# GpSimd's two rest parts first, then its quantisation steps in a row with two more of them; VectorE's scale steps in one unit

## The diff under test

GpSimd now does both low parts first and then steps 7, 10, 12, 13 and 14 of the quantisation, ahead of both residuals; steps 10 and 13 were VectorE's. VectorE's steps 3 to 6 stand together behind the maxima of unit 3, steps 8 and 9 in unit 7, step 11 in unit 9. Two increments of a new semaphore, on which nothing waits, stand ahead of GpSimd's two new steps.

```diff
-        quant = sem("quant")
+        quant, quant_begun = sem("quant"), sem("quant_begun")
...
-        Q_SLOTS = ((), (), (1, 2), (3, 4), (5,), (6,), (8,), (9, 10), (11,), (), (13,), ())
+        Q_SLOTS = ((), (), (1, 2), (3, 4, 5, 6), (), (), (), (8, 9), (), (11,), (), ())
...
                         pool.wait_ge(quant, n * Q_STEPS + k)
+                        if k in (10, 13):
+                            pool.sem_inc(quant_begun, 1)
                         if k == 7:
                             ins = pool.tensor_tensor(blocks(qt_x), blocks(qt_w), per_block(qt_i), ALU.mult)
+                        elif k == 10:
+                            ins = pool.tensor_scalar(qt_m[:], qt_m[:], 1.0, 1.5 * 2.0 ** 22, ALU.max, ALU.mult)
+                        elif k == 13:
+                            ins = pool.tensor_scalar(qt_y[:], qt_y[:], 6.0, -6.0, ALU.min, ALU.max)
                         elif k == 12:
...
                         if has_far:
                             lo_part(far, q_r, qp[1], q_mid, qp[2], q_lo)
+                            lo_part(far, k_r, kp[1], k_mid, kp[2], k_lo)
                         if has_now:
                             quantise(now.n, 7)
-                        if has_far:
-                            lo_part(far, k_r, kp[1], k_mid, kp[2], k_lo)
-                        if has_now:
+                            quantise(now.n, 10)
                             quantise(now.n, 12)
+                            quantise(now.n, 13)
+                            quantise(now.n, 14)
                         if has_old:
                             residual(old, 0)
-                        if has_now:
-                            quantise(now.n, 14)
-                        if has_old:
                             residual(old, 1)
...
                         elif k == 9:
                             ins = nc.vector.tensor_scalar(bits(qt_m), bits(qt_x), 0x7F800000, None, ALU.bitwise_and)
-                        elif k == 10:
-
-                            ins = nc.vector.tensor_scalar(qt_m[:], qt_m[:], 1.0, 1.5 * 2.0 ** 22, ALU.max, ALU.mult)
                         elif k == 11:
...
-                        elif k == 13:
-                            ins = nc.vector.tensor_scalar(qt_y[:], qt_y[:], 6.0, -6.0, ALU.min, ALU.max)
```

## What the kernel has to compute

```python
# x: (16, 256, 256); 16 heads, head size 16, latent size 64
k_eff = (Wdq.T @ Wuq.T @ Wuk); v_eff = (Wuv.T @ Wo.T)        # folded per head
c_kv = x @ Wdkv.T
q = x @ Wdq.T @ Wuq.T
scores = (q . k_eff) . c_kv / sqrt(16), causal mask
x = layernorm(x + softmax(scores) @ c_kv @ v_eff)

def quantize_to_mxfp4(w, bs=32):            # up: (256, 1024), down: (1024, 256)
    wb = w.reshape(K // bs, bs, N)
    amax = max(abs(wb), axis=1)
    scales = exp2(floor(log2(maximum(amax, 1e-30))) - 2)
    x = wb / scales
    q = sign(x) * FP4_GRID[digitize(abs(x), FP4_MIDS)]   # 0, .5, 1, 1.5, 2, 3, 4, 6
    return q, scales

x = layernorm(x + gelu(x @ (q_up * s_up) + up_bias) @ (q_dn * s_dn) + down_bias)
```

## The kernel as it stood

| what | value |
|---|---|
| median of 3 runs | 466.54 us (464.39 to 470.07) |
| the profiled execution's own time | 464.81 us |
| span of the profile | 463.1 us |
| TensorE (PE) busy | 400.0 us, 86% |
| VectorE (DVE) busy | 373.0 us, 81% |
| ScalarE (ACT) busy | 295.4 us, 64% |
| GpSimd (POOL) busy | 165.4 us, 36% |

### Its profile

The page is one execution under the profiler, slowest core; times in us unless marked ns, Lnnn a source line. Parts: engine busy times, 40 slices in busy tenths (PEclk is TensorE's granted clock), DMA queues, the critical chain, the costliest instruction groups (busy, mean ns, idle before and its releaser), DMA issues. The chain is left out here.

```text
span 463.1 us, 13482 instructions
## 1 busy us (share of the span) xinstructions
PE 400.0 (86%) x4917; PEld 314.6 (68%) x4917; DVE 373.0 (81%) x888; ACT 295.4 (64%) x535; POOL 165.4 (36%) x308
## 2 busy tenths in 40 slices
PE   6348989999999988998999989858999999999980
PEld 4226667776776766676676667436999888888870
DVE  3217889999999999999999998677656886786776
ACT  2213667787786777777678665645777666667650
POOL 8101214333432433333333241234007347347451
PEclk9657899999999999999999998886999999999995
DMA  6695545554545554554454450000000100110112
GB/s 114 147 245 149 147 136 159 140 145 117 159 131 136 140 156 121 142 139 129 128 149 140 108 137 26 4 2 1 1 1 0 47 27 21 45 45 0 47 45 92
DMA packets 47014, 44.25 MB, mean 96 GB/s; under 512 B 5378, under 2 KB 46602, under 8 KB 46960
## 3 DMA queue, kind: packets, MB, share of 16 engines
q1 hardware_dynamic: 45952, 42.42, 32.7%
q0 software_dynamic: 288, 0.42, 1.2%
q10 hardware_dynamic: 720, 0.66, 0.6%
HBM read 11.21 MB, written 4.19 MB: 33 GB/s over the span
## 5 line engine op out<-in xcount | busy, mean ns | idle before, releaser
L583 ACT ACTIVATE p<-bank 128x512 f32<-128x512 f32 x192 | 111.1, 603 | 60.1 <-PE bank L320 59.9
L805 DVE TENSOR_REDUCE nmax<-bank 128x4 f32<-128x512 f32 x192 | 129.1, 680 | 13.3 <-PE bank L320 11.7
L320 PE MATMUL bank<-k_stk,q_stk 103*128 103x128 bf16 x768 | 77.1, 225 | 4.8 <-DVE nmax L805 2.8
L320 PE MATMUL bank<-q_stk,k_stk 106*128 106x128 bf16 x768 | 75.1, 221 | 3.0 <-DMA q_stk<-nmT 3.0
L320 PE MATMUL bank<-p,v_sb 128*32 128x256 f32 (+1 forms) x1024 | 69.3, 343 | 0.1
L1239 DVE TENSOR_TENSOR h_lo<-h_f,h_hi 128x512 fp32r<-128x512 f32 x64 | 52.9, 835 | 19.9 <-ACT h_hi L1136 19.8
L1128 ACT ACTIVATE h_f<-bank,up_bias 128x512 f32<-128x512 f32 x64 | 44.1, 688 | 38.2 <-PE bank L1091 36.3
L1101 PE MATMUL bank<-w_q,h_hi 128*128 128x256 f32 x256 | 65.9, 291 | 0.7 <-DVE h_lo L1239 0.5
L1101 PE MATMUL bank<-w_q,h_lo 128*128 128x256 f32 x256 | 63.9, 280 | 0.0
L320 PEld LDWEIGHTS bank<-k_stk,q_stk 103*128 103x128 bf16 x768 | 46.6, 99 | 20.6 <-DVE nmax L805 5.1
L320 PEld LDWEIGHTS bank<-q_stk,k_stk 106*128 106x128 bf16 x768 | 51.4, 99 | 5.8 <-DMA q_stk<-nmT 3.6
(11 more groups left out here) (147 smaller groups left out, 719.3 us busy)
## 6 DMA issues: line engine op xcount, KB each, us to landing
q_stk<-q_part SPq DMA_DIRECT2D x96, 128.0 KB, 2.4
k_stk<-k_part SPq DMA_DIRECT2D x91, 128.0 KB, 2.4
x_in<-in_L_attn_x_dram SPq DMA_DIRECT2D x16, 256.0 KB, 3.5
xr<-in_L_attn_x_dram SPq DMA_DIRECT2D x16, 256.0 KB, 3.5
out_dram<-y SPq DMA_DIRECT2D x8, 512.0 KB, 3.0
cc<-cc_low SPq DMA_DIRECT2D x32, 64.0 KB, 2.0
w_raw<-in_L_ffn_up_kernel_dram SPq DMA_DIRECT2D x1, 1024.0 KB, 6.2
w_raw<-n_L_ffn_down_kernel_dram SPq DMA_DIRECT2D x1, 1024.0 KB, 7.5
```

The lines of the kernel that those rows point to most:

```text
L320: return nc.tensor.matmul(o, lhsT, rhs, start=start, stop=stop, **kw)
L583: nc.scalar.activation(dst, PS2[u % 2][:, :].rearrange("p (h q) -> p h q", h=G), ACT.Exp, scale=SCALE).then_inc(exp_done, 1)
L805: nc.vector.tensor_reduce(nmax[:, u % 3, h0:h0 + G], PS1[u % 2][:, :].rearrange("p (h k) -> p h k", h=G), axis=AX_X, op=ALU.max, negate=Tr ...
```

## A guess before measuring

VectorE and TensorE limit each other in the attention stage; with VectorE relieved by 1.5 us a batch, TensorE becomes the limit. Of at most 1.3 us, 0.7 over 15 batches gives 466.5 - 10.5 = 456 us, range 449.5 to 464.5.

## Timing with the edit

Slower: a run takes 1.1% more time than it did.

| | before | after |
|---|---|---|
| median, 9 runs each | 466.14 us (464.39 to 470.07) | 471.42 us (470.60 to 474.24) |
| span of the profile | 463.1 us | 472.5 us |
| VectorE busy in the span | 373.0 us | 361.9 us |
| GpSimd busy in the span | 165.4 us | 187.8 us |

The ratio after to before is 1.0108, with a 95% interval of 1.0085 to 1.0131: 1% slower, about 5 us. VectorE has less to do and the kernel takes longer. The profiled execution of the kernel after was the slowest of its nine (474.24 us), so the two spans lie further apart than the medians do.

A forecast was written before the change was run, and what follows sets the result against it.

The forecast's parts named there:

- steps 10 and 13: Quantisation steps in the attention stage; moving them off VectorE was to save 0.21 and 0.56 us a batch.
- 1.5 us a batch from VectorE: Attention stage: VectorE's net relief in a batch of 16.6 us, down to about 15.1 us.
- 0.7 us from the batch: Attention stage: the part of the possible 1.3 us a batch expected to be realised, over 15 batches 10.5 us.
- step 8: VectorE's quantisation step, read as held up by GpSimd's k operation; moved to a later unit, about 0.9 us more saved.
- the 1.3 us that TensorE's work left: Attention stage: the most that can come out of a batch once TensorE becomes the limit.
- The cap of 15.3 us a batch by TensorE's work: Attention stage: TensorE's work in a batch of 16.6 us is 15.3 us, so it becomes the limit.
- The added GpSimd steps fill gaps of its timeline: GpSimd, attention stage: only step 11 and the last transpose need the added steps, with over 0.5 us to spare.
- 0.7 us each: Cost to GpSimd of each added step, estimated from its operations of that size.
- about 0.15 us: VectorE's steps 3 to 6 as a chain of small operations: this much dearer in all than before.
- The other side: GpSimd's new row meets VectorE's small steps, each waiting about 1 us: small loss, 470 us; no chance of its own.
- the 6 in 100: Whole kernel: chance given to its being slower by over 2%.
- 42 in 100: Whole kernel: chance given to a time within 2% of the kernel before.

## Looking back

### Why the prediction was wrong

The main cause of the measured loss: in its new order GpSimd starts its first residual just ahead of the first cast of the maxima's split (VectorE takes the row maxima apart into bf16 parts), and VectorE's cast is held until the residual is done, 0.66 us in place of 0.18, in 14 of 16 batches and on the path to the next maxima. With only that residual moved behind the casts the kernel took 463.1 us in place of 471.4, and a batch in the steady middle of the attention stage 16.20 in place of 16.68 us. The second cause, nearly as large, is the row of four scale steps (steps 3 to 6 of the quantisation) ahead of the k rest part, VectorE's operation on the keys that TensorE waits for: with two of them put back in later units alone the kernel took 464.2 us. With both mended it took 457.7 us. The kernel before took 466.1.

Point by point:

- The forecast took 1.5 us a batch from VectorE and 0.7 us from the batch. Its parts came: the quantisation's steps 10 and 13 are gone from VectorE, and step 8 takes 0.28 us in place of 1.23. With both losses mended the steady batch fell from 16.5 to 15.85 us, 0.65 us, and the kernel to 457.7 us where 456 was forecast for the change. The forecast described a kernel that the change was not quite. The 0.7 itself was a choice within the 1.3 us that TensorE's work left, not worked out, and that it fits is partly luck.
- The cap of 15.3 us a batch by TensorE's work was not reached. With both losses mended TensorE was busy 15.0 of the 15.85 us, and at the border of a batch it still waited about 0.85 us for the maxima. In the middle of the batch it is VectorE that waits: after the change 17.0 us for TensorE between 60 and 280 us, before it 2.2.
- "The added GpSimd steps fill gaps of its timeline; only step 11 and the last transpose need them" is the step that failed. The question was asked for the consumers of the added steps, and there the answer was right: no steady batch shows VectorE waiting for them. The question wasn't asked for what stands behind them on GpSimd. Steps 12, 13 and 14 in a row, 0.73, 0.40 and 0.62 us, push the residual from about 1.7 us ahead of the cast to 0.1 us ahead of it. The two added steps were taken to cost GpSimd 0.7 us each; they took 1.07 and 0.40 us, so their sum was right by luck.
- The four scale steps were taken to cost "about 0.15 us" more. The term was mis-sized: it was counted as work of VectorE, but the two additional steps stand ahead of the k rest part, which came 0.42 us later. TensorE's transposes of x, which wait for it, came 0.32 us later, and the batch lost 0.34 us. In addition step 6 then starts within 0.05 us of the start of GpSimd's q low part, and lost the race in three batches at 1 us each; with GpSimd's q low part made to wait for step 6 alone the kernel took 468.2 us.
- The other side had been described as it came: collisions of step 6 with GpSimd's q low part and of the casts with a residual, 470 us. It had no chance of its own: the 6 in 100 stood for a loss of over 2%, and 470 us, like the 471.4 measured, lies within 2%, where 42 in 100 covered small gains and small losses alike. The range ended at 464.5 us and left it out. The one size that was wrong in it is the wait, about 1 us each: the cast's is 0.48 us, and step 6's 1 us came in three batches only. The times for a better chance were in the trace of before: the cast started 0.14 us behind the end of step 14 there, and step 8, held up for the same reason, had just been priced at 0.9 us. A mechanism that is counted as a gain where it is removed has to be looked for with the same care where the new order may create it.

### What to carry to other kernels

When operations are moved to GpSimd or reordered there, lay GpSimd's new timeline beside VectorE's and mark each cast, each `tensor_scalar` and each operation with two inputs in SBUF of VectorE that would start while a GpSimd operation runs; here even one of 0.18 us then lasted until the other engine's operation was done (0.66 us, and 1.15 us for one of 0.17). Work taken from an engine helps only where that engine sets the pace: here the gain lay in the middle of the batch, where VectorE now waits for TensorE, and the losses at its border and ahead of the k rest part, where TensorE waits for VectorE. A change that bundles several moves is best judged by the batch time with each undone; here 0.65 us of gain stood against 0.48 and 0.34 us of loss. Beside it belongs the granted clock of each batch that stands out: a batch of 16.3 us at 1.00 took 17.2 us at 0.87.

### What the runs showed that was not expected

GpSimd's two new operations of 128x256 f32 differ by far: `max, mult` with constants took 1.07 us in each batch, `min, max` 0.40 us, beside 0.62 us for a product and 0.73 us for a difference of two tensors of that size. The steady batches hid the 1.07 us; only in the last, with no maxima left to take, did VectorE wait 1.29 us for it. Why the two differ wasn't tried.

The hold-up is decided by hundredths of a microsecond: the quantisation's step 6, a 128x8 operation of VectorE, took 0.17 us when it started 0.05 us ahead of GpSimd's operation and 1.15 us when 0.04 us behind. One and the same program had both, by batch. GpSimd's own operation took 1.16 us in either order.
